# Pairs of layer 0 in six chunks of up to 128 rows, and the last 40 rows stacked for one f32r matmul

## The diff under test

Chunks 0 to 5 keep their 117 rows, and chunks 0 to 3 get up to 11 more (128, 127, 126 and 125 rows): the windows of x0 are loaded in two parts, 117 rows and the rest. The 40 pairs that remain are the seventh chunk (`LAST`), four runs of ten rows, whose two factors are loaded by eight DMAs of their own into `left` and into `bz`. In quads 0 to 3 the seventh chunk is summed in f32, as before. From quad 4 on ScalarE rounds its products to f32r (`z_stack`), VectorE takes the remainder (`z_low`), two DMAs set the rounded part and the remainder below it, and one f32r matmul of 120 rows multiplies the three by `w0_stack` (weights rounded, remainder, rounded), made once in quad 1. The order in which the chunks are multiplied and summed changes accordingly. At the start, the 40 pairs of the first tile are picked by two matmuls and multiplied apart from the others.

```diff
-CHUNKS = -(-SHIFTS // SPC)
 REP = SPC * F
-XROWS = REP + CHUNKS - 1
+XROWS = P
+STEP = 6
+CHUNKS = STEP + 1
+LAST = STEP
+EXTRA, EXTRA_CHUNKS = 21, 4
+RUN = 10
+RUNS = [(11, 29), (11, 30), (11, 31), (11, 32)]
+LEFT_ROWS = RUN * len(RUNS)
...
-MULTIPLIED_IN = {(0, 0): [2], (0, 1): [3], (1, 0): [4], (1, 1): [5], (2, 0): [6]}
+MULTIPLIED_IN = {(0, 0): [LAST], (0, 1): [2], (1, 0): [3], (1, 1): [4], (2, 0): [5]}
...
-SUMMED_AFTER = {(0, 2): 0, (0, 5): 1, (0, 8): 2, (1, 1): 3, (1, 8): 4, (2, 8): 5, (3, 2): 6}
+SUMMED_AFTER = {(0, 2): 0, (0, 8): 1, (1, 1): 2, (1, 8): 3, (2, 5): 4, (2, 8): LAST, (3, 2): 5}
...
+STACKED_FROM = 4
+SPLIT_LAST_AFTER = (1, 4)
...
 def chunk_rows(c):
-    return F * sum(c + CHUNKS * a < SHIFTS for a in range(SPC))
+    return LEFT_ROWS if c == LAST else P - c if c < EXTRA_CHUNKS else REP
+
+def window_parts(c):
+    n = chunk_rows(c)
+    return [(0, REP)] + ([(REP, n)] if n > REP else [])
...
+            def load_runs(q, landed):
+                if q - 1 >= STACKED_FROM:
+                    sp.wait_ge(z_lo_made, q - STACKED_FROM)
+                else:
+                    sp.wait_ge(z_used, CHUNKS * (q - 1) + summed(q - 1).index(LAST) + 1)
+                for n, (l, r) in enumerate(RUNS):
+                    at = slice(RUN * n, RUN * (n + 1))
+                    sp.dma_start(left[at, :], x0[l:l + RUN, q % 2, :]).then_inc(landed, 16)
+                    sp.dma_start(bz[at, LAST, :], x0[r:r + RUN, q % 2, :]).then_inc(landed, 16)
+
+            def stack(q):
+                sp.wait_ge(z_lo_made, q - STACKED_FROM + 1)
+                sp.dma_start(z_stack[LEFT_ROWS:2 * LEFT_ROWS, :].bitcast(F32),
+                             z_stack[0:LEFT_ROWS, :].bitcast(F32)).then_inc(z_stacked, 16)
+                sp.dma_start(z_stack[2 * LEFT_ROWS:, :].bitcast(F32), z_low.bitcast(F32)).then_inc(z_stacked, 16)
...
             for q in range(1, QUADS):
                 sp.wait_ge(x0_made, q + 1)
                 share_rows(q, shared[q % 2])
-                for c in range(1, CHUNKS):
+                for c in range(1, LAST):
                     cut_window(q, c, cut[q % 2])
+                load_runs(q, runs_ld[q % 2])
                 if q + 1 < QUADS:
                     lay_out(q + 1)
...
+                if q >= STACKED_FROM:
+                    stack(q)
...
+            def split_last(q):
+                act.wait_ge(z_made, CHUNKS * q + multiplied(q).index(LAST) + 1)
+                if q > STACKED_FROM:
+                    act.wait_ge(z_used, CHUNKS * q)
+                nc.scalar.copy(z_stack[0:LEFT_ROWS, :], bz[0:LEFT_ROWS, LAST, :]).then_inc(z_hi_made, 1)
...
+            nc.vector.tensor_copy(chunk_cols[:, 0:STEP, REP:P], sym_rows(EXTRA, STEP, P - REP))
+            for n, (l, r) in enumerate(RUNS):
+                v, u = max(l, r % F), min(l, r % F)
+                ins = nc.vector.tensor_copy(chunk_cols[:, LAST, RUN * n:RUN * (n + 1)], sym_rows(F * v + u, 1, RUN)[:, 0, :])
             ins.then_inc(w0_summed, 1)
...
+            dve.wait_ge(first_moved, 3)
+            nc.vector.tensor_tensor(bz[:, 5, 0:P], ps_y[:, 2, 0:P], xa[:, 0:P], ALU.mult).then_inc(first_z, 1)
+            dve.wait_ge(first_moved, 4)
+            nc.vector.tensor_copy(bz[0:LEFT_ROWS, LAST, 0:P], ps_y[0:LEFT_ROWS, 3, P:2 * P]).then_inc(first_right, 1)
+            dve.wait_ge(first_right, 1)
+            nc.vector.tensor_tensor(bz[0:LEFT_ROWS, LAST, 0:P], ps_y[0:LEFT_ROWS, 3, 0:P], bz[0:LEFT_ROWS, LAST, 0:P],
+                                    ALU.mult).then_inc(first_z, 1)
...
+                if ti == SPLIT_LAST_AFTER[0] and STACKED_FROM <= q + 1 < QUADS:
+                    n = q + 1 - STACKED_FROM
+                    dve.wait_ge(z_hi_made, n + 1)
+                    wait(dve, z_stacked, 32 * n)
+                    nc.vector.tensor_tensor(z_low, bz[0:LEFT_ROWS, LAST, :], z_stack[0:LEFT_ROWS, :].bitcast(F32),
+                                            ALU.subtract).then_inc(z_lo_made, 1)
...
-                pe.wait_ge(z_made, CHUNKS * q + c + 1)
-                nc.tensor.matmul(ps_x1[:], w0t[0:r, c, :], bz[0:r, c, :], start=c == 0,
-                                 stop=c == CHUNKS - 1).then_inc(z_used, 1)
+                if c == LAST and q >= STACKED_FROM:
+                    pe.wait_ge(w0_stacked, 32)
+                    pe.wait_ge(z_stacked, 32 * (q - STACKED_FROM + 1))
+                    w, z = w0_stack[:], z_stack
+                else:
+                    pe.wait_ge(z_made, CHUNKS * q + multiplied(q).index(c) + 1)
+                    w, z = w0t[0:r, c, :], bz[0:r, c, :]
+                nc.tensor.matmul(ps_x1[:], w, z, start=c == 0, stop=c == summed(q)[-1]).then_inc(z_used, 1)
```

More of the change, by code:

```diff
@@ L62 @@
 REDUCTIONS = 2
-MULTIPLIED_IN = {(0, 0): [2], (0, 1): [3], (1, 0): [4], (1, 1): [5], (2, 0): [6]}
+MULTIPLIED_IN = {(0, 0): [LAST], (0, 1): [2], (1, 0): [3], (1, 1): [4], (2, 0): [5]}
 MULTIPLIED_AHEAD = {(3, 1): [0, 1]}
+FOURTH_MULTIPLIED_IN = {(0, 0): [2], (0, 1): [3], (1, 0): [LAST], (1, 1): [4], (2, 0): [5]}
 GATHERED_IN = {(0, 1): range(0, 2), (1, 1): range(2, 4), (2, 1): range(4, 8), (3, 0): range(8, 9),
@@ L76, with multiplied, summed @@
 THIRD_TURNED_AFTER, THIRD_KEPT_AFTER = (3, 1), (3, 3)
-SUMMED_AFTER = {(0, 2): 0, (0, 5): 1, (0, 8): 2, (1, 1): 3, (1, 8): 4, (2, 8): 5, (3, 2): 6}
-THIRD_SUMMED_AFTER = {(0, 4): 0, (0, 7): 1, (0, 9): 2, (1, 2): 3, (1, 8): 4, (2, 8): 5, (3, 2): 6}
+SUMMED_AFTER = {(0, 2): 0, (0, 8): 1, (1, 1): 2, (1, 8): 3, (2, 5): 4, (2, 8): LAST, (3, 2): 5}
+FOURTH_SUMMED_AFTER = {(0, 4): 0, (0, 7): 1, (0, 9): 2, (1, 2): 3, (1, 8): LAST, (2, 8): 4, (3, 2): 5}
 SECOND_SUMMED_AFTER = {(1, 9): 0, (2, 1): 1, (2, 3): 2, (2, 5): 3, (2, 7): 4, (3, 0): 5, (3, 2): 6}
+STACKED_FROM = 4
+SPLIT_LAST_AFTER = (1, 4)
+def multiplied(q):
+    return [0, 1, LAST, 2, 3, 4, 5] if q >= STACKED_FROM else [0, 1, 2, 3, LAST, 4, 5] if q == 3 else list(range(CHUNKS))
+def summed(q):
+    return [0, 1, 2, 3, 4, LAST, 5] if q >= STACKED_FROM else multiplied(q)
 FIRST_SUMMED_AFTER = {2: [0], 3: [1], 4: [2], 5: [3], 6: [4], 7: [5, 6]}
@@ L112 @@
 RING = 4
-SYM = F + CHUNKS - 1
+SYM = F + STEP - 1
 def wait(engine, semaphore, value):
@@ L130, in chunk_rows, with share_parts @@
 def chunk_rows(c):
-    return F * sum(c + CHUNKS * a < SHIFTS for a in range(SPC))
+    return LEFT_ROWS if c == LAST else P - c if c < EXTRA_CHUNKS else REP
+def window_parts(c):
+    n = chunk_rows(c)
+    return [(0, REP)] + ([(REP, n)] if n > REP else [])
+WINDOWS = sum(len(window_parts(c)) for c in range(1, LAST))
+def share_parts():
+    return [(F * a, F * (a + 1), -STEP * a % F) for a in range(SPC)] + [(REP, P, EXTRA)]
 def build(nc, dense_ctx, ids, bases, table, W_top1, b_top1, W_top2, b_top2, W_top3, W0, b0, W1, b1, W2, b2, out):
@@ L186, in build @@
         g_lo = [x[:, par, :] for par in range(2) for x in (x1_hi, x1_lo)]
+        left = g_hi[0:LEFT_ROWS, 1, :].bitcast(F32)
+        z_low = g_hi[0:LEFT_ROWS, 2, :]
+        z_stack = g_hi[0:3 * LEFT_ROWS, 0, :]
+        w0_stack = sb("w0_stack", [3 * LEFT_ROWS, H], F32R)
+        w0_low = sb("w0_low", [LEFT_ROWS, H], F32R)
         xt = sb("xt", [P, 2, QT, F])
@@ L203, in build @@
         y_row = flat_prod[:, 0:B]
-        w0_sym = flat_prod[:, 0:CHUNKS * REP]
+        w0_sym = flat_prod[:, 0:CHUNKS * P]
         wt1 = emb_room[:].rearrange("p (c m) -> p c m", m=M1)
@@ L221, in build @@
         sym = flat_g[:, sym_at:sym_at + SYM * F]
-        pick = flat_g[:, sym_at + SYM * F:sym_at + SYM * F + REP]
+        pick_at = sym_at + SYM * F
+        pick = flat_g[:, pick_at:pick_at + P]
+        pick_runs = flat_g[:, pick_at + P:pick_at + P + 2 * LEFT_ROWS]
+        window_at = pick_at + P + 2 * LEFT_ROWS
+        window = flat_g[:, window_at:window_at + P + STEP]
         h1 = g_all
@@ L237, in build @@
         first_x0, first_xa_moved, first_xa = sem("first_x0"), sem("first_xa_moved"), sem("first_xa")
-        first_moved, first_z = sem("first_moved"), sem("first_z")
+        first_moved, first_right, first_z = sem("first_moved"), sem("first_right"), sem("first_z")
         first_summed, first_x1_hi, first_x1_lo = sem("first_summed"), sem("first_x1_hi"), sem("first_x1_lo")
@@ L250, in build @@
         first_shared = sem("first_shared")
-        first_window = [None] + [sem(f"first_window_{c}") for c in range(1, CHUNKS)]
+        first_window = [None] + [sem(f"first_window_{c}") for c in range(1, LAST)]
         z_made, z_used = sem("z_made"), sem("z_used")
+        runs_ld = [sem("runs_ld_0"), sem("runs_ld_1")]
+        first_runs = sem("first_runs")
+        z_hi_made, z_lo_made, z_stacked = sem("z_hi_made"), sem("z_lo_made"), sem("z_stacked")
+        w0_hi_made, w0_lo_made, w0_stacked = sem("w0_hi_made"), sem("w0_lo_made"), sem("w0_stacked")
         x1_hi_made, x1_lo_made = sem("x1_hi_made"), sem("x1_lo_made")
@@ L269, in build, with share_rest @@
         block = ctx.enter_context(nc.Block())
-        def share_rest(queue, a):
-            at = -CHUNKS * a % F
```

(138 more changed lines are left out.)

## The computation

```python
B, F0, D = (512, 39, 16)          # batch, fields, embedding size; 128 outputs per layer
def _cin_layer(X0, Xi, W, b):
    Wr = W.reshape(H, F0_, Fi)
    return jnp.einsum('hjk,bjd,bkd->bhd', Wr, X0, Xi) + b[None, :, None]
X0 = embedded_features            # (512, 39, 16)
Xi = X0
for W, b in Ws:                   # W0: 128 x 39*39, W1 and W2: 128 x 39*128
    Xi = _cin_layer(X0, Xi, W, b)
    res.append(Xi.sum(axis=2))
return jnp.concatenate(res, axis=1)
```

## Where the time went without the edit

| | |
|---|---|
| time, median of 3 runs | 691.57 us (688.71 to 694.27) |
| profiled execution | 693.61 us, its span 691.7 us |
| granted TensorE clock, mean | 0.99 |
| TensorE matmuls busy | 666.2 us (96%) |
| ScalarE | 568.0 us (82%) |
| VectorE | 511.7 us (74%) |
| GpSimd | 444.2 us (64%) |
| chain that ended last | PE 87%, ACT 3%, issue 2%, DVE 2%, POOL 2%, DMA 2%, SPq 1% |

### One profiled run, no edit

One profiled execution on the slowest core, in us unless ns is written; L12 is line 12 of the kernel. 1 busy time (PEld: TensorE's weight loads), 2 busy tenths in 40 slices (PEclk: granted clock), 3 DMA queues, 4 the chain that ended last, 5 costly groups with the idle time before them and its releaser, 6 DMA issues.

```text
span 691.7 us, 10371 instructions
## 1 busy us (share of the span) xinstructions
PE 666.2 (96%) x2686; PEld 490.6 (71%) x2686; DVE 511.7 (74%) x984; ACT 568.0 (82%) x1997; POOL 444.2 (64%) x437
## 2 busy tenths in 40 slices
PE   4599989899999999999999999999999999999998
PEld 4566667577777777777777777777777777776683
DVE  4577886687778877777777777777777787888680
ACT  2477877789888988889898889888889898998672
POOL 6548365687777778778778878777787746333000
PEclk9799999999999999999999999999999999999999
DMA  6212142323334343331321313131313132004300
GB/s 208 75 36 66 7 99 50 85 63 70 100 93 96 97 95 95 69 95 17 112 42 30 73 10 92 7 96 8 97 7 97 5 104 68 1 1 165 131 1 0
DMA packets 107532, 46.02 MB, mean 67 GB/s; under 512 B 80897, under 2 KB 92941, under 8 KB 107474
## 3 DMA queue, kind: packets, MB, share of 16 engines
q1 hardware_dynamic: 101427, 42.82, 23.6%
q0 software_dynamic: 5120, 1.29, 2.1%
q10 hardware_dynamic: 927, 1.26, 0.7%
HBM read 13.81 MB, written 5.24 MB: 28 GB/s over the span
## 4 chain that ended last, share of the span: by engine, by line
PE 87%; ACT 3%; issue 2%; DVE 2%; POOL 2%; DMA 2%; SPq 1%; another core or an unknown queue 0%; ACTq 0%; DVEq 0%; POOLq 0%
PE ps_y L976 19%; PE ps_y L978 19%; PE ps_y L977 19%; PE ps_x L901 13%; PE ps_g L993 4%; ACT prod L606 2%; PE ps_tr L870 1%; PE ps_y L1037 1%; PE ps_y L1039 1%; PE ps_y L1038 1%; PE ps_y L1051 1%; DMA room<-room 1%; PE ps_y L987 1%; POOL room L423 1%; PE ps_y L915 1%
## 5 line engine op out<-in xcount | busy, mean ns | idle before, releaser
L606 ACT ACTIVATE prod<-ps_y,xt 128x128 f32<-128x128 f32 x1792 | 494.5, 442 | 78.1 <-PE ps_y L978 67.8
L976 PE MATMUL ps_y<-w_hi,x_hi 128*128 128x512 f32 (+1 forms) x640 | 312.5, 488 | 6.1 <-DVE prod L797 3.3
L978 PE MATMUL ps_y<-w_hi,x_lo 128*128 128x512 f32 (+1 forms) x640 | 249.6, 390 | 0.0
L977 PE MATMUL ps_y<-w_lo,x_hi 128*128 128x512 f32 (+1 forms) x640 | 249.6, 390 | 0.0
L428 POOL TENSOR_TENSOR prod<-prod 128x512 f32<-128x512 f32 x112 | 144.7, 1292 | 107.3 <-ACT prod L606 101.0
L797 DVE SCALAR_TENSOR_TENSOR prod<-ps_y,xt,prod 128x128 f32<-128x128 f32 x576 | 164.1, 343 | 48.7 <-PE ps_y L978 47.1
L399 POOL DMA_INDIRECT rows<-in_table,index x160 | 154.5, 966 | 61.0 <-issue 27.9
L804 DVE TENSOR_REDUCE prod<-prod 128x128 f32<-128x1536 f32 (+1 forms) x64 | 120.6, 1884 | 64.5 <-ACT prod L606 64.3
L976 PEld LDWEIGHTS ps_y<-w_hi,x_hi 128*128 128x128 f32 x640 | 120.8, 189 | 63.6 <-issue 23.0
L977 PEld LDWEIGHTS ps_y<-w_lo,x_hi 128*128 128x128 f32 x640 | 121.0, 189 | 47.1 <-issue 24.0
L423 POOL TENSOR_TENSOR room<-room 117x512 f32<-117x512 f32 (+1 forms) x105 | 135.1, 1293 | 13.2 <-DMA room<-room 13.1
(11 more groups left out here) (118 smaller groups left out, 328.5 us busy)
## 6 DMA issues: line engine op xcount, KB each, us to landing
room<-room SPq DMA_DIRECT2D x75, 234.0 KB
room<-room SPq DMA_DIRECT2D x45, 78.0 KB
emb_room<-rows SPq DMA_DIRECT2D x168, 5.0 KB
rows<-in_table,index POOLq DMA_INDIRECT x160
w_hi_dram<-g_all SPq DMA_DIRECT2D x5, 512.0 KB
w_lo_dram<-g_all SPq DMA_DIRECT2D x5, 512.0 KB
room<-room SPq DMA_DIRECT2D x15, 156.0 KB
g_all<-in_L_rec_W SPq DMA_DIRECT2D x9, 256.0 KB, 5.2
```

The costliest lines, as they stand in the source:

```text
L606: ins = nc.scalar.activation(prod[:, SLOT[k] + m // 2, :, m % 2], ps_y[:, g % YBANKS, m * H:(m + 1) * H], ACT.Copy, scale=xt[:, q % 2, ti, ...
L976: nc.tensor.matmul(y, hi, w1_hi[:, cols], start=True, stop=False)
L977: nc.tensor.matmul(y, hi, w1_lo[:, cols], start=False, stop=False)
L978: nc.tensor.matmul(y, lo, w1_hi[:, cols], start=False, stop=True).then_inc(y_made, 1)
```

## On the chip

Run time went up by 2.6%.

| | before | after |
|---|---|---|
| time, median of 10 runs each | 691.54 us (688.01 to 694.27) | 708.94 us (706.98 to 710.84) |
| ratio | 1 | 1.0258 (95%: 1.0234 to 1.0282), slower |
| span of the profiled execution | 691.7 us | 711.2 us |
| TensorE matmuls busy | 666.2 us | 661.4 us |

The page of the changed kernel: busy time by engine, the span in 40 slices, and the chain that ended last.

What follows compares the result with a forecast made beforehand. TensorE was taken to set the pace from quad 1 on. From 691.6 us, 7.4 saved, 1.0 added for ScalarE and VectorE work coming through and 1.5 for the start gave 686.7 us, range 682.5 to 692.0.

Steps and rivals of the forecast that it cites:

- The step that failed: SyncE's loads: further loads of ten rows and two stacking copies have time to land before the summing tile; no time added.
- TensorE's saving: Layer 0's seventh chunk, quads 4 to 15: 0.85 us in f32 becomes 0.23 us in f32r, saving 7.4 us in all.
- The 1.5 us forecast for the chain to the first x1: At the start: stacked rows' copy and product behind two more hand-overs, five small copies for W0's pair sums, about 1.5 us.
- The rival that was named: Stacked quads' second tile: copy and subtraction delay TensorE's buffers, up to 15.8 us, 701.5 us; slower by over 1%: 0.08.

## Afterwards

### Why the prediction was wrong

**The main cause.** The change cuts layer 0's loads into more copies: per quad, 20 in place of 9 (and two more that stack), all issued by SyncE, which takes 0.72 to 0.80 us for each (medians by line of the kernel). Twelve instead of nine stand ahead of the first window's product, eight more ahead of the 40 rows' product and of the layout copies of the next quad. GpSimd's work stands in one order, the product of the 40 rows third, so that one late product delays those behind it, and TensorE waited 22.7 us for products where it had waited 2.4 us. With the twelve further loads left out and all else kept, stacking too, the kernel took 678.2 us against 693.9 us of the kernel before; the latter with eleven spare copies per quad took 712.0 us against 693.9 us; and with the further loads cut to 64 bytes a row, it still took 707.8 us against 693.9 us. So the number of issues on the queue makes the loss, not the bytes, not the new order of the chunks and not the stacking. That the same copies on another engine's queue would cost less is not shown; no run moved them.

About half of the loss comes ahead of the stacked sums, in quads 1 to 3: the last f32 matmul of layer 0 in quad 3 started at 163.5 us instead of 153.9 us, 9.6 of the 19.5 us by which the spans differ. In quad 2, where the eight loads stand ahead of the layout copies of the next quad, those started 16.3 us after the quad's first copy instead of 7.4 us. That matmul started at 163.0 us in the kernel before with spare copies, and at 150.3 us in the changed kernel without the further loads.

**The step that failed.** The prediction put the eight loads of ten rows and the two stacking copies at nothing, as running on queues with time to land before the tile that sums them, and the four loads of rows 117 and up do not occur in it. It did not add up the issues on SyncE's queue; the same queue's rows of the kernel before gave the price: 4.80 us for six window copies, 2.51 us for three shared ones. GpSimd already waited 0.26 us there for the windows, so that there was no slack: with three further issues ahead of it, 2.5 us of the queue, the first window's product started 12.7 us after the quad's first copy instead of 11.2 us. With the four loads of rows 117 and up left out alone, the kernel took 683.7 us, with the eight of ten rows left out alone 690.3 us. The Trainium skill's page "DMA: Bandwidth & Descriptors", in the section "Issuing engines are not separate DMA queues", calls the sequencer's time for starting a DMA "usually small relative to the DMA itself". For one copy the trace agrees, 0.8 us of issue against the 2.9 us from the end of the last issue to the product. But the issues add up: in the quad shown, twelve took 9.9 us.

**TensorE's saving was right, but incomplete.** The forecast was 0.62 us in each of twelve quads, 7.4 us, as the f32 chunk of 0.85 us becomes one f32r matmul of 0.23 us. With the waits away, a quad in the middle took 36.70 us (from one quad's sum over x1 to the next, 192.33 to 229.03) against 37.71 us before (197.65 to 235.36): 1.01 us less; over the twelve quads 4 to 15 it is 433.5 us against 445.1 us, 0.96 us a quad. The other part is the transposes of the gathered rows. They now load 128 columns as weights and not 123, and take 0.39 us instead of 0.70 us a quad, 0.31 us less, about 4.6 us in 15 quads. The prediction did not see this; 0.62 + 0.31 = 0.93 of the 1.01 us.

**Why so little of that saving showed in the slow kernel.** From the copy of x0 in a quad's third tile to the fourth product in the next quad's second tile, the pace is SyncE's and GpSimd's. The seventh chunk is summed in that stretch, in the third tile behind the transposes that x0 is copied from, and what TensorE saves there it waits for: with the 40 rows summed in f32 again it waited 13.4 us for products, with the stacking 22.7 us. The times agree: the kernel that summed the 40 rows in f32 again took 711.3 us against 693.9 us, where the changed kernel took 708.9 us against 691.5 us, ratios of 1.0251 and 1.0258. With or without the stacking the ratio is the same within its interval (1.0181 to 1.0321 for the former).

**The clock on top.** After one wait of 2.13 us the granted clock stood at 0.56 to 0.59 for about 4 us, and f32r matmuls of 512 columns came 0.42 us apart instead of 0.23 us; in quad 2, after a wait of 2.7 us, it stood at 0.50 from 120 to 126 us. Three quads, from one sum over x1 to the next, had a mean below 1.00: 0.93 over 48.83 us (quad 2), 0.96 over 40.22 us and 0.96 over 39.48 us. By estimate that is 0.07 x 48.83 + 0.04 x 40.22 + 0.04 x 39.48 = 6.6 us; it comes after some waits only and is the smaller part.

**The start.** The 1.5 us forecast for the chain to the first x1 is not settled by these runs. The first f32r matmul of layer 1 began at 34.53 us instead of 33.25 us, but behind it the matmuls came 0.23 us apart at once (34.84 to 35.08), where they had come 0.43 us apart (34.29 to 34.72), and quad 0's x1 was summed at 48.16 us instead of 47.88 us. The five other profiled kernels with the same start as the changed one began that matmul between 31.9 and 35.3 us, so that 1.3 us cannot be told from the spread of single executions. What the term did not count is quads 1 to 3, which lost 9.3 us.

**The rival that was named** for the slower side, the rounding copy and the subtraction reaching TensorE through the buffers, at 701.5 us, is not what happened: without both the kernel was as slow.

### What to carry to other kernels

A copy within SBUF cost its issuer a nearly fixed time here, 0.72 to 0.80 us whether it carried 117 rows of 2 KB or ten rows of 64 bytes, so count the issues of a queue between the event that frees them and the first consumer, as one counts the work of an engine. Here a saving of 0.62 us a quad was lost because three further copies stood ahead of a product that already waited for the last one, and eight more ahead of the next. Where the busiest engine shows no gap, look for the loop with the least slack next to it: here copy of x0, SyncE, GpSimd, TensorE. And compare the first rounds apart from the middle ones: about half of this loss lies in quads 1 to 3.

### What the runs showed of the hardware that was not expected

- In the transposes of the gathered rows a weight load of 128 columns is faster than one of 123: the medians are 208 ns at 128x128 and 321 ns at 128x123 (f32, weight-load rows of the two traces). By the Trainium skill's page "TensorE: Matmul & The Clock Gate", section "LDWEIGHTS (loading the stationary operand)", the time grows with the columns, so that 123 would be the cheaper; the trace shows the opposite here. No run shows why.
- SyncE's time for one issue hardly depends on what it carries: 0.73 us for ten rows of 2 KB and for ten rows of 64 bytes.
